# Tokens routed and scattered chunk by chunk inside the block MLP, with the clearing of the expert rows moved to the Mamba stage

### What is the reference?

```python
logits = x @ gate_w + gate_b
probs = jax.nn.softmax(logits, axis=-1)
idx = jnp.argmax(probs, axis=-1)
prb = jnp.take_along_axis(probs, idx[:, None], axis=1)[:, 0]
one_hot = jax.nn.one_hot(idx, E, dtype=jnp.float32)
pos = (jnp.cumsum(one_hot, axis=0) * one_hot).sum(-1).astype(jnp.int32) - 1
kept = pos < C
pos_safe = jnp.where(kept, pos, C)
buf = jnp.zeros((E, C, D), dtype=h.dtype).at[idx, pos_safe].set(x, mode='drop')
hmid = jax.nn.relu(jnp.einsum('ecd,edf->ecf', buf, w1) + b1[:, None, :])
ybuf = jnp.einsum('ecf,efd->ecd', hmid, w2) + b2[:, None, :]
y_tok = ybuf[idx, jnp.minimum(pos, C - 1)] * (prb * kept)[:, None]
```

### Which lines change?

The routing phase is gone. The MLP step i chooses the experts of chunk i - 2 (VectorE, `pick`), counts them with eleven small bf16 matrix products (TensorE, `count`), and turns the counts of chunk i - 3 into row indices (VectorE, `place`); GpSimd scatters that chunk straight from `xcur` after its additions. The normalization of the next chunk into the same buffer waits for these scatters. A row carries eight shifted logits in place of a weight and a padding column (264 floats for 258), and the experts phase takes exp, sum and reciprocal of them. The rows are cleared in the Mamba stage, one sixteenth at a time, and the first expert's weights and all biases are loaded in step 1 of the MLP.

```diff
-ROW = C + 2
+ROW = C + EXPERTS
 # mamba_phase, sync engine
+                if s.j == 0:
+                    sp.dma_start(rows[s.n], zero[:, :].unsqueeze(1).broadcast_to([P, SPAN, ROW])).then_inc(zeroed, 16)
 # mlp_phase, sync engine
-                    sp.dma_start(rows[i + 1], zero[:, :].unsqueeze(1).broadcast_to([P, SPAN, ROW])).then_inc(zeroed, 16)
...
-                if has(i, "c"):
-                    sp.wait_ge(x_normed, ONE + i)
-                    stand(sp, stood)
-                    sp.dma_start(of_chunk(xw, i - 1)[:, :, 0:C], xcur[:, q]).then_inc(xn_stored[q], 16)
...
+                if isinstance(i, int) and i == 1:
+                    for dst, src in ahead:
+                        sp.dma_start(dst, src).then_inc(ahead_loaded, 16)
 # mlp_phase, GpSimd
+            def scatter(c, q):
+                pool.wait_ge(idx_ready, ONE + c + 1)
+                stand(pool, stood)
+                for t in range(4):
+                    pool.indirect_dma_start(
+                        out=xbuf, out_offset=bass.IndirectOffsetOnAxis(ap=sidx[:, q, t:t + 1], axis=0),
+                        in_=xcur[:, q, t, :], in_offset=None, bounds_check=EXPERTS * CAP - 1,
+                        oob_is_err=False).then_inc(scattered, 16)
...
+                if has(i, "r"):
+                    scatter(i - 3, q)
             run(pool, step)
+            scatter(N - 2, 0)
+            scatter(N - 1, 1)
+            pool.wait_ge(scattered, 64 * N)
 # mlp_phase, TensorE
+            def count(c):
+                pe.wait_ge(hot_ready, ONE + c + 1)
+                pe.wait_ge(placed, ONE + c)
+                pe.matmul(ps_c[:, :, :].rearrange("p t e -> p (t e)"), tri[:, :], hot[:, :, :].rearrange("p t e -> p (t e)"), start=True, stop=False)
+                for t in range(4):
+                    pe.matmul(ps_c[:, t, :], ones[:, :], acc[:, :], start=False, stop=False)
+                for t in range(1, 4):
+                    for b in range(t):
+                        last = pe.matmul(ps_c[:, t, :], ones[:, :], hot[:, b, :], start=False, stop=(t == 3 and b == 2))
+                last.then_inc(counted, 1)
...
                     turn(i, "c", lambda t, k: xcur[:, q, t, k * P:(k + 1) * P], x_normed)
+                if has(i, "l"):
+                    count(i - 2)
 # mlp_phase, VectorE
+            def pick(c, q):
...
+                sh, nums = xcur[:, q, :, C:], num[:, :].unsqueeze(1).broadcast_to([P, 4, E])
+                dve.wait_ge(lg_ready, ONE + c + 1)
+                stand(dve, stood_dve)
+                link(dve.tensor_reduce(mx[:, :], lgc[:, :, :], AX.X, ALU.max))
+                link(dve.tensor_tensor(sh, lgc[:, :, :], mx[:, :].unsqueeze(2).broadcast_to([P, 4, E]), ALU.subtract))
+                link(dve.tensor_scalar(cand[:, :, :], sh, 0.0, -float(E), ALU.is_equal, ALU.mult))
+                link(dve.scalar_tensor_tensor(cand[:, :, :], cand[:, :, :], float(E), nums, ALU.add, ALU.add))
+                link(dve.tensor_reduce(idx[:, :], cand[:, :, :], AX.X, ALU.min))
+                dve.tensor_tensor(hot[:, :, :], nums, idx[:, :].unsqueeze(2).broadcast_to([P, 4, E]), ALU.is_equal).then_inc(hot_ready, 1)
+            def place(c, q):
+                dve.wait_ge(counted, ONE + c + 1)
+                stand(dve, stood_dve)
+                dve.tensor_reduce(here[:, :], hot[:, :, :].rearrange("p t e -> p e t"), AX.X, ALU.add)
+                link(dve.tensor_tensor(inc[:, :, :], ps_c[:, :, :], hot[:, :, :], ALU.mult))
+                dve.tensor_tensor(acc[:, :], acc[:, :], here[:, :], ALU.add).then_inc(placed, 1)
+                link(dve.tensor_reduce(pos[:, :], inc[:, :, :], AX.X, ALU.add))
+                link(dve.tensor_scalar(over[:, :], pos[:, :], float(CAP), float(E * CAP), ALU.is_gt, ALU.mult))
+                link(dve.scalar_tensor_tensor(slot[:, :], idx[:, :], float(CAP), pos[:, :], ALU.mult, ALU.add))
+                link(dve.scalar_tensor_tensor(slot[:, :], slot[:, :], -1.0, over[:, :], ALU.add, ALU.add))
+                link(dve.tensor_copy(sidx[:, q, :], slot[:, :]))
+                dve.tensor_copy(dst, slot[:, :]).then_inc(idx_ready, 1)
...
                 last.then_inc(var_ready, 1)
+                if has(i, "r"):
+                    place(i - 3, q)
...
                     last.then_inc(h_normed, 1)
+                if has(i, "l"):
+                    pick(i - 2, j)
                 if has(i, "c"):
-                    dve.wait_ge(xn_stored[q], ONE + (h + j if h is not None else (i - 1) // 2) * 16)
+                    if has(i, "r"):
+                        dve.wait_ge(scattered, (i - 2) * 64)
+                        stand(dve, stood_dve)
...
-def routing_phase(nc, ctx, lg, tri, scat, xw):
...
 # experts_phase
-            load_w(0)
-            sp.wait_ge(scattered, 64 * N)
             load_x(0, 0)
...
+                act.activation(ex[:, q], xr[:, q, :, C:], ACT.Exp)
                 act.activation(xt[:, q, 0, :], ps_x[:, q, :], ACT.Copy).then_inc(x_high, 1)
...
-                dve.tensor_copy(wc[:, q, :], xr[:, q, :, C])
+                dve.tensor_reduce(sm[:, :], ex[:, q], AX.X, ALU.add)
                 dve.tensor_tensor(xt[:, q, 1, :], ps_x[:, q, :], xt[:, q, 0, :], ALU.subtract).then_inc(x_copied, 1)
+                dve.wait_ge(x_copied, ONE + n + 2)
+                dve.reciprocal(wc[:, q, :], sm[:, :]).then_inc(wc_ready, 1)
```

More of the change, by code:

```diff
@@ L935, in mamba_phase @@
     state = sb("state", [P, 2, S, K])
+    zero = sb("mb_zero", [P, ROW])
+    SPAN = EXPERTS * CAP // (N * P)
+    rows = xbuf[0:EXPERTS * CAP, :].rearrange("(n p t) c -> n p t c", n=N, p=P)
     bcd = scratch(nc, "mb_bc", (2, BC, CH))
@@ L1147, in _ @@
             load(1, 1, 0)
+            sp.wait_ge(zero_set, ONE + 1)
             run(sp, begin, step, lambda s: store(2 * N - 1, 1, N - 1))
+            sp.wait_ge(zeroed, ONE + 16 * N)
             sp.wait_ge(mo_stored, ONE + 32 * N)
@@ L1486, in _ @@
         def _(pool):
+            pool.memset(zero[:, :], 0.0).then_inc(zero_set, 1)
             pool.memset(keep[:, :], 1.0).then_inc(consts, 1)
@@ L1649, in mlp_phase @@
     N = B * NCH
-    SPAN = EXPERTS * CAP // (N * P)
     FB = 4
@@ L1655, in mlp_phase @@
     b2, gb = sb("b2", [P, C]), sb("gb", [P, EXPERTS])
-    eps, zero = sb("eps", [P, 1]), sb("zero", [P, ROW])
+    eps = sb("eps", [P, 1])
+    E = EXPERTS
+    tri, ones, hot, acc = sb("tri", [P, P], BF16), sb("ones", [P, P], BF16), sb("hot", [P, 4, E], BF16), sb("acc", [P, E], BF16)
+    num, lgc, mx, cand, idx = sb("num", [P, E]), sb("lgc", [P, 4, E]), sb("mx", [P, 4]), sb("cand", [P, 4, E]), sb("idx", [P, 4])
+    inc, pos, here, over, slot, sidx = sb("inc", [P, 4, E]), sb("pos", [P, 4]), sb("here", [P, E]), sb("over", [P, 4]), sb("slot", [P, 4]), sb("sidx", [P, 2, 4], U32)
     min_, bin_, tin = sb("m", [P, 2, 4, C]), sb("back", [P, 2, 4, C]), sb("t1", [P, 2, 4, C])
@@ L1666, in mlp_phase @@
     ps_l = ctx.enter_context(nc.psum_tensor("ml_ps_l", [P, 4 * EXPERTS], F32))
-    w_loaded, consts, zeroed = sem("w_loaded"), sem("consts"), sem("zeroed")
+    ps_c = ctx.enter_context(nc.psum_tensor("ml_ps_c", [P, 4, EXPERTS], F32))
+    w_loaded, consts, ahead_loaded = sem("w_loaded"), sem("consts"), sem("ahead_loaded")
+    picked, hot_ready, counted, placed, idx_ready, scattered = (
+        sem(n, 0 if n == "scattered" else ONE) for n in ("picked", "hot_ready", "counted", "placed", "idx_ready", "scattered"))
     m_loaded = [sem(f"m_loaded{j}") for j in range(2)]
@@ L1677, in mlp_phase @@
     l_ready, lg_ready, stood, m_copied = sem("l_ready"), sem("lg_ready"), sem("stood"), sem("m_copied")
+    stood_dve, placing = sem("stood_dve"), sem("placing")
     def run(eng, step):
@@ L1682, in run @@
         step(1, 1, None)
-        with eng.Fori(0, (N - 4) // 2) as h:
-            step(h * 2 + 2, 0, h)
-            step(h * 2 + 3, 1, h)
+        step(2, 0, None)
+        step(3, 1, None)
+        with eng.Fori(0, (N - 6) // 2) as h:
+            step(h * 2 + 4, 0, h)
+            step(h * 2 + 5, 1, h)
         step(N - 2, 0, None)
@@ L1693, in has @@
             return True
-        return {"load": i + 2 < N, "a": i + 1 < N, "b": 0 <= i < N, "c": i >= 1, "l": i >= 2}[what]
+        return {"load": i + 2 < N, "a": i + 1 < N, "b": 0 <= i < N, "c": i >= 1, "l": i >= 2, "r": i >= 3}[what]
     def loads(i, j, h):
-        return h + 2 + j if h is not None else (i + 1) // 2 + 1
+        return h + 3 + j if h is not None else (i + 1) // 2 + 1
     def use(i, what):
@@ L1832, in step @@
                     turn(i, "c", lambda t, k: xcur[:, q, t, k * P:(k + 1) * P], x_normed)
+                if has(i, "l"):
+                    count(i - 2)
                 if isinstance(i, int) and i == N:
                     logits(i)
+                    count(N - 1)
             pe.wait_ge(w_loaded, ONE + 16 * N_MLP_W)
@@ L1877, in biased_logits, with link @@
                 dve.wait_ge(l_ready, ONE + i)
```

(111 more changed lines are left out.)

42 lines of the change are left out of this document (20 added, 22 removed).

### Where does the old version spend its time?

One profiled execution on the slowest core, in us unless ns is written; L12 is line 12 of the kernel. 1 busy time (PEld: TensorE's weight loads), 2 busy tenths in 40 slices (PEclk: granted clock), 3 DMA queues, 4 the chain that ended last, 5 costly groups with the idle time before them and its releaser, 6 DMA issues. The chain is left out here.

```text
span 7396.2 us, 168489 instructions
## 1 busy us (share of the span) xinstructions
PE 6294.4 (85%) x57540; PEld 4374.4 (59%) x57540; DVE 6136.6 (83%) x8266; ACT 4533.7 (61%) x6735; POOL 6095.1 (82%) x4049
## 2 busy tenths in 40 slices
PE   8799999999999848888888888888888887683996
PEld 6667777677777624555555555555555555453885
DVE  5488988898899739999999999999999999572663
ACT  2278888888888626666666666666666665221332
POOL 3489999999999619999999999999999998334665
PEclk9899999999999868989988989989998897896998
DMA  2411011001100241122122122122122211442223
GB/s 82 111 27 26 6 26 26 20 13 26 26 6 13 78 165 64 61 76 73 55 76 72 56 77 77 54 74 78 59 67 77 67 61 44 137 142 96 79 78 108
DMA packets 245185, 473.21 MB, mean 64 GB/s; under 512 B 89052, under 2 KB 150168, under 8 KB 223600
## 3 DMA queue, kind: packets, MB, share of 16 engines
q1 hardware_dynamic: 227696, 426.13, 18.3%
q10 hardware_dynamic: 10880, 25.28, 0.9%
q0 software_dynamic: 6144, 15.93, 0.7%
HBM read 344.15 MB, written 107.23 MB: 61 GB/s over the span
## 5 line engine op out<-in xcount | busy, mean ns | idle before, releaser
L1587 DVE TENSOR_TENSOR_SCAN hh<-mb_ps_da,state,hh 128x512 f32<-128x512 f32 x2016 | 2455.4, 1272 | 81.3 <-POOL hh L1510 58.5
L1510 POOL TENSOR_TENSOR hh<-dtx,bb 128x1024 f32<-128x1024 f32 x1024 | 2402.4, 2371 | 125.6 <-PE mb_ps_y L1214 117.1
L704 POOL TENSOR_TENSOR p_lo<-p_turned 128x512 bf16<-128x512 f32 x2048 | 2055.5, 1039 | 133.7 <-ACT p_turned L681 78.8
L1378 ACT ACTIVATE mb_ps_da<-dt,amat 128x512 f32<-128x512 f32 x2016 | 1374.2, 686 | 1017.2 <-DVE hh L1587 1004.2
L1214 PEld LDWEIGHTS mb_ps_y<-ident,hh 128*128 128x128 f32 x8192 | 1003.7, 149 | 720.4 <-issue 340.3
L1214 PE MATMUL mb_ps_y<-ident,hh 128*128 128x128 f32 x8192 | 1154.1, 288 | 276.9 <-POOL hh L1516 224.4
L718 DVE TENSOR_SCALAR_CACHE_REDUCE prob<-ps_s 128x1024 f32<-128x1024 f32 x1024 | 1246.3, 1217 | 62.5 <-PE ps_s L609 62.5
L675 ACT ACTIVATE prob<-prob,nmx 128x1024 f32<-128x1024 f32 x1024 | 1171.3, 1144 | 19.2 <-DVE nmx L723 19.2
L1594 DVE TENSOR_TENSOR hh<-hh,mb_ps_c 128x1024 f32<-128x1024 f32 x768 | 925.5, 1205 | 120.5 <-PE mb_ps_c L1201 119.9
L681 ACT ACTIVATE p_turned<-ps_t 128x512 f32<-128x512 f32 x1280 | 737.0, 597 | 362.4 <-PE ps_t L622 362.2
L634 PE MATMUL ps_o<-v,p_turned 128*128 128x129 bf16 x8192 | 876.3, 223 | 7.1 <-issue 4.5
(11 more groups left out here) (247 smaller groups left out, 8476.0 us busy)
## 6 DMA issues: line engine op xcount, KB each, us to landing
bb<-mb_bc SPq DMA_DIRECT2D x128, 1024.0 KB, 4.7
cc<-mb_bc SPq DMA_DIRECT2D x256, 256.0 KB, 3.2
mb_u<-u SPq DMA_DIRECT2D x32, 512.0 KB, 4.5
m_dirs<-dtx SPq DMA_DIRECT2D x32, 512.0 KB, 8.3
ex_w<-in_L_ffn_w SPq DMA_DIRECT2D x16, 1024.0 KB, 7.4
xbuf<-ml_zero SPq DMA_DIRECT2D x16, 645.0 KB, 7.5
ex_xr<-xbuf SPq DMA_DIRECT2D x40, 258.0 KB, 2.8
ybuf<-ex_ys SPq DMA_DIRECT2D x40, 256.0 KB, 2.2
```

Source lines behind the costliest of these rows:

```text
L704: pool.tensor_tensor(lo[:, k, ms, :], pt[:, k, ms, :], hi_view[:, k, ms, 1::2], ALU.subtract).then_inc(lo_ready, 1)
L1378: act.activation(decay(s, q, e), dt[:, j, blk, :], ACT.Exp, scale=amat[:, j, blk, r % S:r % S + 1]).then_inc(da_ready, 1)
L1510: pool.tensor_tensor(hh[:, r % RING], dtx[:, j, half(r // S)], bb[:, r % S, :].unsqueeze(1).broadcast_to([P, HK, CH]), ALU.mult).then_inc( ...
L1587: dve.tensor_tensor_scan(h, a, h, state[:, s.j, q % S, blk:blk + 1], ALU.mult, ALU.add).then_inc(scanned, 1)
```

### How long did it take before?

| what | value |
|---|---|
| median of three runs | 7408.8 us (7406.42 to 7416.18) |
| the profiled execution: its time / its span | 7398.29 us / 7396.2 us |
| TensorE busy | 6294.4 us (85%) |
| VectorE busy | 6136.6 us (83%) |
| GpSimd busy | 6095.1 us (82%) |
| ScalarE busy | 4533.7 us (61%) |
| mean granted TensorE clock | 0.914 |
| DMA | 473.21 MB, 64 GB/s over the span |

### What was expected?

The prediction put the scatter stretch before the experts on the path and the MLP period down to TensorE's chain, with a scatter loop as close: 7408.8 - 86 + 34 + 3 = 7360 us, between 7324 and 7398.

### What happened to the run time?

The changed kernel takes 7326.2 us (median of 4 runs, 7321.7 to 7329.6), the kernel before 7407.6 us (7406.3 to 7416.2) beside it.

The account below looks back on a forecast made before the run.

Parts of the forecast that it names:

- The saving at the end: Between last logits and experts: 110 us removed, 24 us left there by estimate, so about 86 us saved.
- Landing and change of phase: After the last four scatters: landing 2.7 us at the median, one change of phase about 4 us.
- the splitting of weights: Before the first expert: splitting its weights, until now hidden under the scatters, and the first row load, 6 us.
- The 86 us read as 64 scatters: Between MLP and experts: 64 GpSimd scatters fill 86 us with TensorE idle, 1.34 us for one scatter.
- The cost in the loop: MLP loop: period grows from 20.3 to 22.7 us, 2.4 us over 14 periods, 34 us added.
- The term for stretching: MLP loop: VectorE and GpSimd stretch each other where they overlap, adding 1 us more a period.
- TensorE's chain: MLP loop: hidden matmuls, activation and output matmuls set the 20.3 us period; eleven count matmuls add 1.3 us.
- loop through the scatters: MLP loop: t1 load, two GpSimd additions, four scatters, landing, then normalization; t2 addition ends about 1 us later.
- Clearing and early loads: Clearing moved into the Mamba stage and early weight loads should find free DMA time; 3 us put on them.
- The way to the other side: MLP loop: scatters land near 12.4 us instead of 2.7, adding 136 us, 7496 us; chance of slower 0.07.

### Why was the prediction right in direction and too high?

**Main cause.** The kernel is faster because 60 of 64 scatters no longer stand in one row between the MLP and the experts, where TensorE had nothing to do. With the scatters put back behind the loop, and the loop kept quick by one added wait, the stretch from the end of the MLP loop (its last addition on VectorE) to the first expert product is 122.1 us instead of 50.5: 71.6 us of the 75.5 by which the change shortened it. In the traces of the two kernels the row of scatters went from 83.4 to 4.8 us and the routing ahead of it from 23.8 to 6.0 us; against that the last logits come 8.8 us later after the end of the loop, and from the last scatter to the first expert product it takes 18.9 us instead of 6.8.

**The saving at the end: forecast 86 us, measured 75.5.** From the last logits to the first row in TensorE it took 111.3 us before (6693.15 to 6804.44) and takes 25.7 now (6710.13 to 6735.82). That saves 85.6 us, so the forecast sum came out, but in part by luck. Choosing, counting and placing the last chunk took the 6.0 us put down for them, and the four scatters 4.8 instead of 5.4. Landing and change of phase took 12.0 us instead of 6.7, while from the first row load to the first row in TensorE it took 2.8 us where 6 were put down for this and the splitting of weights. The 86 us read as 64 scatters also held 2.6 us of landing and first load, so one scatter takes 1.30 us and not 1.34. Not counted was what comes ahead of the last logits: from the loop's last addition to them it took 12.0 us before and takes 20.8 now, 5.0 of it because the last normalization waits for the scatters of the chunk whose buffer it takes over. Another 1.3 us went between the first row and the first expert product.

**The cost in the loop: forecast 34 us, measured 6.6. This step failed,** and it is the largest reason why the forecast was too high. The forecast had added 2.4 us to a period of 20.3 us (its two terms, 1.3 us for counting and 1 us for VectorE and GpSimd stretching each other, make 2.3). The new period, 22.7 us against 338.4/15 = 22.6, agreed by luck, as the old one was wrong: 20.3 us was read off two neighbouring output products, and the mean of the kernel before was 331.8/15 = 22.1, with periods from 19.1 to 26.1 us. So only 0.44 us a period were added, and not 2.4. The term for stretching had the wrong sign: TensorE's wait for VectorE's activations fell from 31.3 to 22.4 us over the loop.

**What sets the period, which the forecast had put down to TensorE's chain and to a loop through the scatters.** The loop through the scatters did not bind in the middle of the MLP: VectorE waited for scatters 6.6 us in all, 1.6 and 5.0 us, at the normalizations of the last two chunks. By the waits TensorE's chain did set the period, but its length hangs on VectorE's four activations per chunk, which are held while GpSimd adds; TensorE waits for the fourth. GpSimd adds three times in a row: twice for the residual of one chunk, and then the two Mamba directions of the next. In the kernel before this third addition mostly followed the other two closely, and the activations took 1.78 us each on average instead of 0.69. In each of its four longest periods, 24.5 to 26.1 us, TensorE waited 3.5 to 4.0 us for the fourth activation; of the seven with a wait of 1.1 to 1.4 us, six took 20.4 to 20.8. In the changed kernel GpSimd waits for the indices and issues four scatters between the second addition and the third; the activations run free beside the scatters (0.90 us mean), and the third addition falls on small operations, whose delay costs TensorE only 2.7 us over the loop. What the activations gain, casts and other small operations ahead of them partly lose again.

Two pairs of runs show it. In each, the slow kernel had the third addition and an activation at work at once for 36 to 38 us over the loop, and the same kernel with one added wait for 0. With all scatters taken out of the loop the loop grew from 338 to 366 us, and one wait that holds the third addition back until the activations are done, with no scatter in the loop, brought it to 328 us. In the kernel before with only the clearing moved, the same wait brought the loop from 352 to 311 us and the time from 7416 to 7373 us. In this second pair TensorE's wait for activations fell from 44.7 to 17.7 us over the loop, and its output products from 129.1 to 114.9 us at a mean granted clock of 0.97 instead of 0.93: together 41.2 us, the whole difference. That the clock rises with the shorter wait is seen in both pairs; why it does is not shown.

Between the kernel before and the changed one the same accounts read: 8.9 us less waiting for activations, 8.2 us more in the output products (122.1 to 130.3) at a mean granted clock of 0.92 instead of 0.94, and 7.3 us more in all the rest. To this belong the counting products, 8.6 us busy from 6360 to 6660 us or 0.7 us a chunk where 1.3 was forecast, and the 2.7 us of waiting behind the held small operations. With a second clearing put into the changed kernel's loop the mean granted clock there was 0.95 and the loop 331 us. So how much of the 6.6 us is the added work and how much the clock of one execution stays open.

The Trainium skill, "SBUF — State Buffer", section "Who interferes with whom", says that a VectorE instruction with two inputs in SBUF contends with a GpSimd instruction that reads SBUF, for a pair of ports under an exclusive lock that is held for the whole instruction. The traces agree: the activation has two SBUF inputs and went from 0.69 to as much as 2.8 us beside additions, while the statistics, with one input, stayed at 0.41 us. The same section of the Trainium skill counts copies and casts in a two-port mode among what contends with GpSimd. A cast of 128x4 went from 0.17 to 2.1 us here; in which mode it ran the profile does not show.

**Clearing and early loads: forecast 3 us, measured 1.6** from the start to the end of the MLP's first chunk. That is less than the same stretch varies by among the traces with the clearing there (6341 to 6352 us), so nothing speaks against free DMA time in the Mamba stage. But the forecast put nothing on the clearing's leaving the MLP, and by itself that made the kernel slower: 7416 us against 7389 beside it, and 20 us more in the traced loop. The loads of the Mamba directions then landed in 5.4 us instead of 7.9 at the median, and the third addition closed up to the others; the added wait took the loss away. In the changed kernel that loss does not appear, and a second clearing put back into the loop changed nothing that can be told apart (7324 against 7326 us).

**The way to the other side,** scatters that land after 12.4 us among the MLP's transfers and make the kernel slower, did not come. The 12.4 us had been misread: the view mixes all transfers of the expert rows, and this one was a clearing (7.0 to 12.4 us each). The scatters alone landed in 2.5 us at the median in both kernels, 7.5 at the longest in the kernel before and 3.8 in the loop.

**What stays open.** The medians differ by 81 us and the traced spans by 69. Of the 34 us by which the forecast was too high, the traces explain 20: 27.4 less in the loop, 1.4 less before it and 1.7 less in the experts, against 10.5 us less saved at the end. The rest is mostly that the traced execution of the kernel before was 9 us quicker than its median, and that of the changed kernel 3 us slower. The kernel before has periods of 19 to 26 us and medians from 7389 to 7408 us in three sets, and the changed kernel was timed only beside the slowest of them; that the loop is what varies was not traced run by run.

### What carries over to other kernels?

Work that one engine issues in a row while all others wait is worth its whole length, and spreading it over an earlier loop can cost much less than its busy time says: here 52 scatters of 1.09 us each on GpSimd, and the loop 6.6 us longer. Before pricing a loop, take its mean period over all steps, not the distance of two neighbours, and look for instructions whose mean is far above their shortest: they may be held by another engine. Where VectorE and GpSimd share a loop, the order in which GpSimd's reads fall on VectorE's critical instructions can matter more than the amount of work, and an earlier load or a lighter queue can make it worse.

### What did the runs show of the hardware?

- GpSimd's additions and VectorE's two-input operations ran in turns: three additions (2.35 us when not held) in a row stretched three activations of 0.69 us to 7.60 us together, and the second and third additions took 2.68 and 2.78 us.
- The price of a held instruction was the other engine's instruction, not its own size: a cast of 4 elements a partition took 2.1 us beside an addition of 2.34 us, and 0.17 us elsewhere in the same kernel.
- An indirect scatter of 128 rows kept GpSimd busy for 0.97 us and came every 1.28 us in a row; in the loop one took 1.09 us on average, and two activations beside scatters took 1.29 us. In these runs scatters were thus a filler that left VectorE alone.
- Where one wait delayed GpSimd's third addition and nothing else was changed, TensorE's wait for activations went from 43.7 to 13.8 us in 300, and the mean granted clock over these 300 us was 0.97 instead of 0.91.
